# Writing out the loop over sequences in a decoder layer, with every wait on a constant

## What was changed

The hardware loop over steps 4 to 13 is replaced by the same steps written out, on all five engines. The sequence number is then a Python integer in every step, so each wait has a constant threshold and each transfer a constant address. The order of operations, the tiles and the semaphores stay as they are. The loops over chunks of tokens stay too.

```diff
         def pipeline(eng, step):
 
-            for j in range(-2, LOOP_FROM):
-                step(j)
-            with eng.Fori(LOOP_FROM, B - 2) as j:
-                step(j)
-            for j in range(B - 2, B + 3):
+            for j in range(-2, B + 3):
                 step(j)
...
-        LOOP_FROM = 4
```

## The program it belongs to

```python
x = layernorm(x + latent_attention(x, wq_a, q_a_ln_w, wq_b, wkv_a, kv_a_ln_w, wkv_b, wo))
x = layernorm(x + cross_attention(x, ctx, masks, Wq, bq, Wk, bk, Wv, bv, Wo, bo))

def ffn(x, w_router, w_fc, w_proj):
    top_vals, top_idx = jax.lax.top_k(x_flat @ w_router, 2)
    w_tok = jnp.zeros((N, E)).at[rows, top_idx].add(jax.nn.softmax(top_vals, axis=-1))
    h = jnp.square(jax.nn.relu(jnp.einsum('nc,ecd->ned', x_flat, w_fc)))
    y = jnp.einsum('ned,edc->nec', h, w_proj)
    return jnp.einsum('nec,ne->nc', y, w_tok)
x = layernorm(x + ffn(x, w_router, w_fc, w_proj))
```

## The kernel as it stood

| | |
|---|---|
| time, median of 3 | 870.47 us (868.29 to 872.87) |
| profiled execution: its time, its span | 869.34 us, 867.5 us |
| TensorE busy | 784.7 us, 90% |
| VectorE busy | 656.8 us, 76% |
| ScalarE busy | 445.2 us, 51% |
| GpSimd busy | 449.5 us, 52% |
| instruction queues (DMA) | 25 packets, 0.41 MB and 20 packets, 0.16 MB |
| instructions in the profile | 18491 |

### Profiler output for the unedited kernel

One profiled execution on the slowest core, in us unless ns is written; L12 is line 12 of the kernel. 1 busy time (PEld: TensorE's weight loads), 2 busy tenths in 40 slices (PEclk: granted clock), 3 DMA queues, 4 the chain that ended last, 5 costly groups with the idle time before them and its releaser, 6 DMA issues. The chain is left out here.

```text
span 867.5 us, 18491 instructions
## 1 busy us (share of the span) xinstructions
PE 784.7 (90%) x5968; PEld 676.8 (78%) x5968; DVE 656.8 (76%) x1505; ACT 445.2 (51%) x946; POOL 449.5 (52%) x584
## 2 busy tenths in 40 slices
PE   2768899999999999999999999998778879989995
PEld 2546688888888888888888888886666668979895
DVE  1335688989999999999999999997576546675855
ACT  0414446656566566665666565665534434444531
POOL 0024557766557566566565665664454424343432
PEclk9869999999999999999999999999898879999998
DMA  8240000000000000000000000001010001010000
GB/s 315 84 189 2 18 20 5 11 26 8 19 25 0 25 19 6 25 12 13 25 0 25 19 6 20 15 7 40 0 31 1 7 7 49 1 49 0 25 1 25
DMA packets 25069, 25.48 MB, mean 29 GB/s; under 512 B 4928, under 2 KB 24128, under 8 KB 24384
## 3 DMA queue, kind: packets, MB, share of 16 engines
q1 hardware_dynamic: 25024, 24.91, 8.7%
HBM read 20.71 MB, written 4.19 MB: 29 GB/s over the span
## 5 line engine op out<-in xcount | busy, mean ns | idle before, releaser
L1435 POOL TENSOR_TENSOR Px<-Px,mxx 128x512 f32<-128x512 f32 x128 | 135.0, 1058 | 107.4 <-DVE mxx L1187 107.3
L1514 POOL TENSOR_TENSOR hsq<-hr 128x512 f32<-128x512 f32 x64 | 71.7, 1121 | 119.6 <-ACT hr L1017 119.6
L1359 DVE TENSOR_TENSOR h2l<-hsq,h2h 128x512 fp32r<-128x512 f32 x64 | 52.2, 826 | 72.2 <-POOL hsq L1514 71.4
L927 ACT ACTIVATE PTx<-sx 128x512 f32<-128x512 f32 x128 | 75.6, 591 | 54.7 <-PE sx L646 54.0
L1184 DVE TENSOR_TENSOR Px<-sx,comb 128x512 f32<-128x512 f32 x128 | 87.1, 680 | 10.0 <-PE sx L636 8.5
L1187 DVE TENSOR_REDUCE mxx<-Px 128x4 f32<-128x512 f32 x128 | 87.8, 686 | 4.4
L919 ACT ACTIVATE Px<-Px 128x512 f32<-128x512 f32 x128 | 80.1, 626 | 18.8 <-POOL Px L1435 18.8
L1017 ACT ACTIVATE hr<-sa 128x512 f32<-128x512 f32 x64 | 38.2, 597 | 95.4 <-PE sa L512 92.4
L1429 POOL TENSOR_TENSOR Pa<-Pa,mxa 128x512 f32<-128x512 f32 x64 | 68.2, 1066 | 36.1 <-DVE mxa L1114 34.8
L1424 POOL TENSOR_TENSOR Qs<-rcos,rsin 128x256 f32<-128x256 f32 x64 | 46.6, 728 | 75.5 <-DVE rcos L1093 75.5
L646 PE MATMUL sx<-ident,Px 128*128 128x128 f32 x512 | 78.2, 276 | 1.9 <-ACT PTx L927 1.4
(11 more groups left out here) (203 smaller groups left out, 2221.9 us busy)
## 6 DMA issues: line engine op xcount, KB each, us to landing
stage<-in_wqnT SPq DMA_DIRECT2D x1, 2048.0 KB, 11.0
stage<-in_wo SPq DMA_DIRECT2D x1, 2048.0 KB, 13.3
xT<-in_xT SPq DMA_DIRECT2D x16, 128.0 KB, 2.5
stage<-in_wfc SPq DMA_DIRECT2D x1, 2048.0 KB, 7.9
stage<-in_wpj SPq DMA_DIRECT2D x1, 2048.0 KB, 13.3
x_res<-in_x SPq DMA_DIRECT2D x16, 128.0 KB, 2.1
ctxT<-in_ctxT SPq DMA_DIRECT2D x16, 128.0 KB, 2.5
x_hbm<-x SPq DMA_DIRECT2D x16, 128.0 KB, 1.7
```

The costliest lines, as they stand in the source:

```text
L927: act.activation(PTx[:, n % 2, :], sx[1][:], ACT.Copy).then_inc(b_pT, 1)
L1435: gp.tensor_tensor(scores, scores, mxx[:, n, :].unsqueeze(2).to_broadcast([128, HC, 128]), ALU.subtract)\
L1514: gp.tensor_tensor(hsq[:, m, :], hr[:, m, :], hr[:, m, :], ALU.mult).then_inc(f_q, 1)
```

## Timing with the edit

The kernel now needs 1.2% less time.

The changed kernel takes 860.86 us (median of 4 runs, 859.18 to 863.15); the kernel before, run beside it, takes 871.64 us (4 runs, 868.29 to 872.87). The ratio is 0.9884, with a 95% interval from 0.9845 to 0.9923, so it is faster by 0.8 to 1.5%. In the profiled executions the spans are 859.7 and 867.5 us, 7.8 us apart, and that difference can be followed instruction by instruction.

The account below looks back on a forecast made before the run. TensorE was taken to bound the changed part. Ten steps at step 14's length win 7.6 us, only 4 if missing work counts; between them 6 us, written as 870.5 - 6.3 = 864.2 us, range 859 to 869.5.

Parts of the forecast that it names:

- the pattern for a written-out step: Step 14, already written out behind the loop, takes 33.62 us; ten steps at that length take 336.2 us.
- the uncut sum: Ten steps at step 14's length take 336.2 us, 7.6 less than the loop's ten passes.
- missing work: Step 14 splits no input two sequences ahead; some 0.4 of 0.78 us per step owed to that, so ten steps win only 4.
- between the two, 6 us: Gain of the ten steps, taken between 7.6 us and 4; the sum then reads 870.5 - 6.3 = 864.2 us.
- TensorE's idle weight loads: Weight loads on TensorE often idle up to 0.2 us, unexplained by a semaphore; 6.0 and 3.6 us in nine steps.
- The jump itself: The loop's jump back: the trace shows no hole there, so what can be won is spread out.
- The way it could have become slower: Code streamed in or step 3's rhythm: ten steps at 35.4 us add 10 us, 880 us; slower by over 0.5%: chance 0.09.
- the rhythm of step 3: Written-out step 3 takes 35.40 us, with GpSimd's work 24.25 against 21.77 us (expert weights); not counted against the change.

## Review

### Why the prediction was right, and which term it sized wrongly

**The cause.** The written-out kernel takes 860.86 us instead of 871.64 (ratio 0.9884, 0.9845 to 0.9923) because VectorE no longer executes, at a few points around its two layer norms, the register instructions that computed the thresholds of its waits. With all engines written out and such instructions put back in only five calls of VectorE's step, 13 of them around the two layer norms, a step took 34.25 to 34.30 us, and the kernel 868.71 us. With 30 of them in all the other calls instead, a step took 33.65 us and the kernel 859.35. A step of the changed kernel takes 33.63 us, a pass of the loop 34.40.

A register instruction cost time where it could start only when VectorE's earlier work was done: it carried the wait for that work, or the operation before it was too short to cover it. In the loop the one that carries the wait for a norm's statistics starts 0.04 us after they end, and the 128x1 copy behind them starts 0.57 us after they began instead of 0.46. The one that carries the wait for TensorE's output projection delays the sum with the residual by 0.18 us. The last pass shows that price by itself: the sum that ends it has a constant threshold already in the kernel before, and this pass takes 34.22 us, 0.18 less than the others.

**Right: the pattern for a written-out step.** The prediction looked for the gain in many small places and not at the jump, and took the one full step that the kernel before had written out behind its loop, 33.62 us long, as the measure. The ten steps of the changed kernel take 33.61 to 33.64 us, 336.26 us together where 10 x 33.62 = 336.2 had been worked out. The saving in the ten steps was 343.83 - 336.26 = 7.57 us, against the 7.6 of the uncut sum.

**Wrong: half the difference was given to missing work.** That pattern step lacks one split of the input, and VectorE is busy 0.73 us less in it. The prediction held that about half of this fell on the path, 0.4 of the 0.78 us per step, and went down from 7.6 us to "between the two, 6 us" by it; in the sum it then subtracted 6.3. It measured as next to nothing: in the changed kernel the steps with the split take 33.63 us and the one step without it 33.61. Of the 0.73 us, the split accounts for 0.34 (VectorE is busy 31.43 us in a full written-out step and 31.09 in the pattern). The other 0.39 us go away with the computed thresholds too, since some operations last longer in the loop: the normalised tokens of the first norm take 1.25 us there and 1.03 written out. So the predicted 864.2 us was 3.3 us too high: 1.3 us are the sum's cut. The other 2.0 us no step of the sum explains: the spans of the two profiled executions are 7.8 us apart and the medians 10.8, and the interval of the ratio covers both.

**Wrong place: TensorE's idle weight loads.** The prediction started from TensorE as the bound of this part, and named idle spots of its weight loads, up to 0.2 us each, as where the gain was spread. The change doesn't take these spots away: on the two lines that it named they came to 6.0 and 3.6 us from 200 to 500 us, to the same with TensorE alone written out, and to 9.3 and 3.6 us in the changed kernel. With TensorE alone written out the kernel took 871.62 us (ratio 0.9996, 0.9966 to 1.0027), and a step 34.43 us. With VectorE alone written out it took 862.57 us (ratio 0.989, 0.9853 to 0.9927), and a step 33.77. Each step is a ring of waits through the engines, and TensorE, 99% busy, was being held back mainly at two points of it: by the rotated queries, which GpSimd makes from VectorE's products, and by the low half of the normalised tokens.

**The jump itself costs nothing here.** With the ten steps written out, the thresholds from a register and no jump back, the first step, which has nearly all of VectorE's register instructions (31 in the stretch measured, of 35), took 34.40 us, exactly a loop pass. The next eight, with about 19 each, took 33.94 to 33.98. The offsets of the operations in the two traces also agree across the place of the jump. The Trainium skill, on its page "Runtime: NRT & Kernel Launch", section "Instruction fetch mechanics", says that a taken branch stalls for a fetch when its target is outside the small window that the engine holds. The loop here gave that rule no occasion. From 225 to 530 us the instruction queues, q8 and q14, move nothing in the kernel before, so no jump left what the engines already held; a pass is 135 instructions on VectorE. What a jump to code that is no longer held costs, no run here shows. The DMA queues between 225 and 530 us, before and after:

```profile
q1 hardware_dynamic: 8368, 4.61, 5.2%
```

```profile
q1 hardware_dynamic: 8512, 4.74, 5.3%
q8 instruction: 22, 0.36, 0.5%
q14 instruction: 17, 0.14, 0.2%
```

**The way it could have become slower did not come.** That was long code that must be streamed in, or the rhythm of step 3, which takes 35.38 us before and 35.20 after. 0.46 MB more of instructions were fetched, while the steps ran too (22 and 17 packets from 225 to 530 us, where the loop had none), and the ten steps took 33.61 to 33.64 us throughout. Step 3, which also splits expert weights, was rightly left out of the sum: none of the ten steps took on its length.

**What remains.** Four engines written out with VectorE in the loop gave 0.12 us per step (867.21 us, ratio 0.996, 0.9938 to 0.9982). As TensorE alone gave nothing, it is probably owed to ScalarE, GpSimd or SyncE; no run separates them. In the trace with VectorE alone written out, what is left is about 0.08 us from GpSimd's rotated queries on and another 0.11 at VectorE's low half of the query latents, which waits for ScalarE. VectorE's part is 0.63 to 0.65 us. Five gaps that are longer in the loop account for 0.55 (0.18 ahead of the sum with the residual, 0.11 and 0.12 ahead of the two copies, 0.07 ahead of each masking operation behind a norm), and the two masking operations themselves, 0.69 us each instead of 0.66, for 0.06 more. Why these last longer stays open.

### What to carry to other kernels

A computed threshold costs nothing while its register instruction runs under an operation that started before it. It costs its full time where that instruction has to wait for the last result itself, or stands behind operations too short to cover it. Look for such places on the engine whose short operations lie on the ring, not on the busiest one, by laying one loop pass over one step that is already written out and watching where the offset grows. Here writing out that one engine's loop brought most of the gain: 862.57 us against 871.67.

### What the runs showed that I had not expected

- 30 register instructions per step cost VectorE 0.02 us and 13 others 0.65 us. The Trainium skill's page "Advanced Engine Details and Errata", section "Sequencer Loop", describes an engine's front part as one that reads instructions in order, queues those for the engine and executes control instructions itself. The runs agree with that picture: a register instruction that ran under the 0.43 us statistics of a norm delayed nothing, and one that began 0.04 us after they ended did.
- The dearest register instruction is the one that carries the wait for TensorE's output projection: VectorE was idle for 0.65 us before the sum with the residual instead of 0.47. The record of that instruction starts 0.17 us before the sum, when the wait has ended, and takes 0.06.
- The operation that writes the normalised tokens x of the first norm, 128x256, takes 1.25 us in the loop, 1.03 written out, and 0.40 in the second norm with the same shape. The long one ends 0.15 us after GpSimd's subtraction on the cross attention's scores Px that runs beside it (471.37 against 471.22 us before, 465.49 against 465.34 after). It ends 0.15 us behind GpSimd in the traces of all eight kernels, though it takes from 1.03 to 1.25 us in them, so its length follows GpSimd's schedule:

```profile
470.12 1.25 DVE L1144 TENSOR_SCALAR x<-r,mv,rs 128x256 f32<-128x256 f32 x1
```

```profile
470.18 1.04 POOL L1435 TENSOR_TENSOR Px<-Px,mxx 128x512 f32<-128x512 f32 x1
```

  Whether the two hold each other up over a shared resource was not tried.
